# Spreading one-hots, keys and additions over the ticks of a two-layer graph network

### Which function is being tuned?

```python
# N = 3125 nodes, D = 256 features, E = 53125 edges sorted by dst
deg = max(segment_sum(ones, dst), 1); n_norm = deg ** -0.5
h = relu(layernorm(x))
# layer 0
agg = segment_sum(edge_weight[:, None] * h[src], dst)
y = agg + eps * h
y = relu(batchnorm(y @ w1.T)) @ w2.T * n_norm
x = x + relu(batchnorm(y)) + h
# layer 1
h = relu(layernorm(x))
msgs = where(rel == r, edge_nn(h[src], W_rel[r], b_rel[r]))      # r in (0, 1)
agg = segment_sum(msgs, dst)
gates = agg @ W_ih.T + b_ih + b_hh
i, f, g, o = split(gates)
hn = sigmoid(o) * tanh(sigmoid(i) * tanh(g))
out = x + mlp3(hn)
```

### What does the change do?

The one-hots of the gathered chunks are made one per tick, 14 chunks ahead, and no more 13 at a time at the end of a group; in layer 0 ScalarE weighs them one by one too. The registers with the 13 addresses of a round are loaded together ahead of the wait, and one addition takes all three planes where two did in layer 0. The keys of a build are made at ticks of their own (`KEYS_AT`, `KEYS0`), further ahead. The high and low halves of a tile's rows have three buffers in layer 0 and not two. Builds, applications and z blocks stand at other ticks: in layer 0 a round's first build comes six ticks behind the tick of the additions and not one, applications stand in every tick, and the z product comes four ticks, its output stage eight ticks behind its input stage.

```diff
-BUILD_AT = {rd * ROUND + 2 * w: rd * WR + w for rd in range(ROUNDS) for w in range(WR)}
-APPLY_AT = {rd * ROUND + 27 + t * 40 // 24: rd * T + t for rd in range(ROUNDS) for t in range(T)}
+BUILD_AT = {rd * ROUND + w * 5 // 2: rd * WR + w for rd in range(ROUNDS) for w in range(WR)}
+APPLY_AT = {rd * ROUND + 33 + t * 34 // 24: rd * T + t for rd in range(ROUNDS) for t in range(T)}
+AHEAD = 14
+KEYS_AT = {k - 3: q for k, q in BUILD_AT.items() if q % WR >= 2}
+KEYS_AT.update({rd * ROUND - 20 + 4 * w: rd * WR + w for rd in range(1, ROUNDS) for w in range(2)})
...
-BUILD0 = {AT0 + rd * SPAN0 + 2 * w: rd * WR + w for rd in range(ROUNDS) for w in range(WR)}
-APPLY0 = {AT0 + rd * SPAN0 + 27 + t * 37 // 24: rd * T + t for rd in range(ROUNDS) for t in range(T)}
+BUILD0 = {AT0 + rd * SPAN0 + 5 + w * 8 // 3: rd * WR + w for rd in range(ROUNDS) for w in range(WR)}
+APPLY0 = {AT0 + rd * SPAN0 + 40 + t: rd * T + t for rd in range(ROUNDS) for t in range(T)}
 ADD0 = {AT0 + rd * SPAN0 + SPAN0 - 1: rd for rd in range(ROUNDS)}
...
+KEYS0 = {k - 4: q for k, q in BUILD0.items() if q % WR >= 2}
+KEYS0.update({AT0 + rd * SPAN0 - 16 + 4 * w: rd * WR + w for rd in range(1, ROUNDS) for w in range(2)})
+KEYS0.update({AT0 - 3 + w: w for w in range(2)})
...
-        hhi, hlo = (sb(n, [P, 2, D], F32R) for n in ("hhi", "hlo"))
+        hhi, hlo = (sb(n, [P, 3, D], F32R) for n in ("hhi", "hlo"))
...
 # TensorE, layer 0
                     if k < TICKS and ordered:
+                        if k >= 2 * CH:
+                            pe.wait_ge(h_w, k - 2 * CH + 1)
                         products(k // CH % 2, k // CH // 2, 0, [k % CH], k < 2 * CH)
...
-                    if k in Z_AT:
-                        z_mm(Z_AT[k])
+                    if k - 4 in Z_AT:
+                        z_mm(Z_AT[k - 4])
...
 # TensorE, layer 1
+                        pe.wait_ge(h_1, k + 1)
                         products(k // CH % 2, TURNS + k // CH // 2, 1, [k % CH])
...
 # ScalarE, layer 0
+            def weigh(m):
+
+                act.wait_ge(h_oh, m - 2 * CH + 1)
+                k = m % (2 * CH)
+                act.activation(oh[:, k, :], ohb[:, k, :], ACT.Copy, scale=stw[:, m // CH % 2, m % CH:m % CH + 1]
+                               ).then_inc(h_w, 1)
...
-                if k == 2 * CH - 1:
-                    weigh(0, 1)
-                    weigh(1, 1)
-                if k > 2 * CH and k % CH == CH - 1 and k // CH + 2 < GG:
-                    weigh(k // CH % 2, k // CH // 2 + 1)
+                if 2 * CH <= k + AHEAD - 1 < TICKS:
+                    weigh(k + AHEAD - 1)
...
 # VectorE
+            def hot(m, layer):
+
+                g, c = divmod(m, CH)
+                if c == 0:
+                    dve.wait_ge(s_st[g % 2], layer * TURNS + g // 2 + 1)
+                to = oh if layer else ohb
+                dve.tensor_scalar(to[:, m % (2 * CH), :], iota[:, 0:P], st[:, g % 2, 2, c:c + 1].bitcast(F32), None,
+                                  ALU.is_equal).then_inc(h_1 if layer else h_oh, 1)
...
+            def load_bases(rd):
+                return [dve.value_load(dbase[0:1, n:n + 1], min_val=0, max_val=N - 1)
+                        for n in range(rd * WR, (rd + 1) * WR)]
+
             def add_round0(rd, group, ordered):
 
+                if ordered:
+                    bases = load_bases(rd)
                 dve.wait_ge(e_ap, (rd + 1) * T)
...
-                    base = dve.value_load(dbase[0:1, n:n + 1], min_val=0, max_val=N - 1)
                     dve.wait_ge(e_add, n)
-                    win = nodes3[:, 0:2, ds(base, W)]
-                    dve.tensor_tensor(win, win, sums[:, 0:2, w * W:(w + 1) * W], ALU.add)
-                    win = nodes3[:, 2, ds(base, W)]
-                    dve.tensor_tensor(win, win, ps[:, 7, w * W:(w + 1) * W], ALU.add).then_inc(e_add, 1)
+                    win = nodes3[:, :, ds(bases[w], W)]
+                    dve.tensor_tensor(win, win, sums[:, 0:3, w * W:(w + 1) * W], ALU.add).then_inc(e_add, 1)
...
-                    if k - 3 in Z_AT:
-                        z_out(Z_AT[k - 3])
+                    if k - 8 in Z_AT:
+                        z_out(Z_AT[k - 8])
```

More of the change, by code:

```diff
@@ L80 @@
 SPAN0, AT0 = 66, 30
-BUILD0 = {AT0 + rd * SPAN0 + 2 * w: rd * WR + w for rd in range(ROUNDS) for w in range(WR)}
-APPLY0 = {AT0 + rd * SPAN0 + 27 + t * 37 // 24: rd * T + t for rd in range(ROUNDS) for t in range(T)}
+BUILD0 = {AT0 + rd * SPAN0 + 5 + w * 8 // 3: rd * WR + w for rd in range(ROUNDS) for w in range(WR)}
+APPLY0 = {AT0 + rd * SPAN0 + 40 + t: rd * T + t for rd in range(ROUNDS) for t in range(T)}
 ADD0 = {AT0 + rd * SPAN0 + SPAN0 - 1: rd for rd in range(ROUNDS)}
-Z = ((0, 40), (1, 66), (2, 92), (3, 118), (4, 144), (12, 163), (5, 170), (6, 196), (7, 222), (13, 229),
-     (8, 248), (9, 274), (14, 295), (15, 298), (10, 302), (11, 313))
+KEYS0 = {k - 4: q for k, q in BUILD0.items() if q % WR >= 2}
+KEYS0.update({AT0 + rd * SPAN0 - 16 + 4 * w: rd * WR + w for rd in range(1, ROUNDS) for w in range(2)})
+KEYS0.update({AT0 - 3 + w: w for w in range(2)})
+Z = ((0, 40), (1, 66), (2, 92), (3, 118), (4, 144), (12, 164), (5, 170), (6, 196), (7, 222), (13, 230),
+     (8, 248), (9, 274), (14, 296), (15, 299), (10, 303), (11, 313))
 Z_AT = {tick: q for q, (_, tick) in enumerate(Z)}
@@ L295, in build @@
         s_st = [sem(f"s_st{h}") for h in range(2)]
-        s_oh = [sem(f"s_oh{h}") for h in range(2)]
+        h_oh, h_w, h_1 = sem("h_oh"), sem("h_w"), sem("h_1")
         s_slot = [sem(f"s_slot{k}") for k in range(2 * CH)]
@@ L323, in build @@
         e_w, s_xr = sem("e_w"), sem("s_xr")
-        s_ohb = [sem(f"s_ohb{h}") for h in range(2)]
         d_mt = [sem(f"d_mt{k}") for k in range(3)]
@@ L537, in products @@
                 if chunks[0] == 0:
-                    if not first:
-                        pe.wait_ge(s_oh[h], turn + 1)
                     pe.wait_ge(s_add[h], turn)
@@ L614, in apply0 @@
                     for k, (part, sel) in enumerate(((hhi, shi), (hlo, shi), (hhi, slo))):
-                        last = pe.matmul(ps[:, 6, h * SC:(h + 1) * SC], part[:, u % 2, cols], sel[:, t, :],
+                        last = pe.matmul(ps[:, 6, h * SC:(h + 1) * SC], part[:, u % 3, cols], sel[:, t, :],
                                          start=(t == 0 and h == 0 and k == 0), stop=(t == T - 1 and k == 2),
@@ L622, in layer0 @@
                 for k in range(END):
-                    if k == TICKS or (k in Z_AT and Z_AT[k] == 0):
+                    if k in Z_AT and Z_AT[k] == 0:
                         pe.wait_ge(s_late, 16)
                     if k < TICKS and ordered:
+                        if k >= 2 * CH:
+                            pe.wait_ge(h_w, k - 2 * CH + 1)
                         products(k // CH % 2, k // CH // 2, 0, [k % CH], k < 2 * CH)
@@ L901, in upper0 @@
             def upper0(u):
-                if u >= 2:
-                    act.wait_ge(e_ap, u - 1)
-                act.activation(hhi[:, u % 2, :], h0[:, u % T, :], ACT.Copy).then_inc(e_hh, 1)
+                if u >= 3:
+                    act.wait_ge(e_ap, u - 2)
+                act.activation(hhi[:, u % 3, :], h0[:, u % T, :], ACT.Copy).then_inc(e_hh, 1)
             def z_act(q):
@@ L919, in _ @@
                     upper0(APPLY0[k + 3])
-                if k + 2 in BUILD0:
+                if k in KEYS0:
                     for a in range(2):
-                        row_weights(2 * BUILD0[k + 2] + a)
+                        row_weights(2 * KEYS0[k] + a)
                 if k in BUILD0:
                     evict0(BUILD0[k])
-                if k in Z_AT:
-                    z_act(Z_AT[k])
-                if k == 2 * CH - 1:
-                    weigh(0, 1)
-                    weigh(1, 1)
-                if k > 2 * CH and k % CH == CH - 1 and k // CH + 2 < GG:
-                    weigh(k // CH % 2, k // CH // 2 + 1)
+                if k - 4 in Z_AT:
+                    z_act(Z_AT[k - 4])
+                if 2 * CH <= k + AHEAD - 1 < TICKS:
+                    weigh(k + AHEAD - 1)
             def bn_std(k):
@@ L1089, in _ @@
             free_at_first(dve, s_mtab, ms["st0"])
-            free_at_first(dve, s_oh[0], s_oh[1])
             def row_moments(k, var, tiles=slice(0, TB), lst=lst, lm=lm):
@@ L1177, in places @@
                 dve.wait_ge(s_st[h], turn + 1)
[L1178 to L1187, removed]
+                one_hots(h, layer, first)
+            def hot(m, layer):
[5 more added lines that the diff above has]
+                                  ALU.is_equal).then_inc(h_1 if layer else h_oh, 1)
             def normalise_raw(h):
@@ L1309, in lower0 @@
                 dve.wait_ge(e_hh, u + 1)
-                dve.tensor_tensor(hlo[:, u % 2, :], h0[:, u % T, :], hhi[:, u % 2, :].bitcast(F32), ALU.subtract
+                dve.tensor_tensor(hlo[:, u % 3, :], h0[:, u % T, :], hhi[:, u % 3, :].bitcast(F32), ALU.subtract
                                   ).then_inc(e_hl, 1)
+            def load_bases(rd):
```

(37 more changed lines are left out.)

### Where does the old version spend its time?

One profiled execution on the slowest core, in us unless ns is written; L12 is line 12 of the kernel. 1 busy time (PEld: TensorE's weight loads), 2 busy tenths in 40 slices (PEclk: granted clock), 3 DMA queues, 4 the chain that ended last, 5 costly groups with the idle time before them and its releaser, 6 DMA issues.

```text
span 1227.4 us, 18248 instructions
## 1 busy us (share of the span) xinstructions
PE 916.3 (75%) x6120; PEld 830.6 (68%) x6120; DVE 644.4 (52%) x2118; ACT 516.2 (42%) x1270; POOL 623.0 (51%) x632
## 2 busy tenths in 40 slices
PE   0558784687577847775769987897997999789775
PEld 0447774577466746675769975786796899679774
DVE  6478334734473436534765538455655654755321
ACT  5567423643364326532436643333432533343122
POOL 6175663565356534654000107777775667567640
PEclk9979887888787968987879998998998999899887
DMA  9132321232122211226001334674474377357420
GB/s 337 33 96 73 87 84 54 65 92 69 55 69 86 73 52 56 85 84 225 13 22 65 119 117 120 187 222 135 144 229 150 102 215 210 91 165 217 120 84 21
DMA packets 84697, 138.84 MB, mean 113 GB/s; under 512 B 12951, under 2 KB 64257, under 8 KB 84481
## 3 DMA queue, kind: packets, MB, share of 16 engines
q0 software_dynamic: 29952, 81.83, 22.4%
q1 hardware_dynamic: 54240, 55.72, 14.4%
q10 hardware_dynamic: 416, 0.17, 0.1%
HBM read 121.36 MB, written 16.31 MB: 112 GB/s over the span
## 4 chain that ended last, share of the span: by engine, by line
PE 50%; DVE 20%; ACT 12%; issue 6%; DVEq 5%; DMA 3%; POOL 2%; ACTq 0%; SPq 0%; POOLq 0%
PE ps L553 8%; PE ps L555 7%; ACT oh L880 5%; PE ps L775 5%; PE ps L615 5%; PE ps L756 5%; DVE ohb L1181 5%; PE ps L711 4%; PE ps L576 3%; PE ps L739 3%; PE ps L688 3%; POOL msg L480 2%; ACT h0t L1054 2%; ACT sel_t L1039 2%; DMA h0t<-message_table 2%
## 5 line engine op out<-in xcount | busy, mean ns | idle before, releaser
L480 POOL DMA_INDIRECT msg<-ln_table,st x286 | 277.1, 969 | 255.7 <-issue 171.2
L480 POOL DMA_INDIRECT msg<-message_table,st x312 | 314.7, 1009 | 170.4 <-issue 126.3
L553 PE MATMUL ps<-oh,msg 128*128 128x128 f32 x1248 | 272.9, 303 | 50.2 <-ACT msg L859 24.9
L553 PEld LDWEIGHTS ps<-oh,msg 128*128 128x128 f32 x1248 | 214.3, 206 | 64.0 <-issue 38.4
L555 PE MATMUL ps<-oh,msg 128*128 128x128 f32 x1248 | 256.5, 289 | 0.0
L555 PEld LDWEIGHTS ps<-oh,msg 128*128 128x128 f32 x1248 | 204.8, 206 | 0.0
L756 PE MATMUL ps<-sel_t,mhi 128*128 128x256 f32 x400 | 109.8, 307 | 13.8 <-DVE mlo L1566 12.7
L880 ACT ACTIVATE oh<-ohb,stw 128x128 f32<-128x128 bf16 x286 | 85.8, 387 | 79.2 <-DVE ohb L1181 79.2
L1310 DVE TENSOR_TENSOR hlo<-h,hhi 128x256 fp32r<-128x256 f32 x100 | 41.9, 424 | 138.3 <-ACT hhi L905 138.3
L1566 DVE TENSOR_TENSOR mlo<-h0t,mhi 128x512 fp32r<-128x512 f32 x100 | 68.9, 691 | 76.8 <-ACT mhi L1048 76.6
L1048 ACT ACTIVATE mhi<-h0t 128x512 fp32r<-128x512 f32 x100 | 63.1, 634 | 107.8 <-PE ps L756 77.6
(11 more groups left out here) (163 smaller groups left out, 1842.5 us busy)
## 6 DMA issues: line engine op xcount, KB each, us to landing
h0t<-message_table SPq DMA_DIRECT2D x100, 256.0 KB, 3.6
xh<-in_x SPq DMA_DIRECT2D x10, 640.0 KB, 8.2
message_table<-h SPq DMA_DIRECT2D x8, 640.0 KB, 4.1
msg<-message_table,st POOLq DMA_INDIRECT x312, 3.1
msg<-ln_table,st POOLq DMA_INDIRECT x286, 2.8
layer_out<-xh SPq DMA_DIRECT2D x5, 640.0 KB, 5.6
h0t<-layer_out SPq DMA_DIRECT2D x15, 200.0 KB
out<-h0t SPq DMA_DIRECT2D x15, 200.0 KB
```

Source lines behind the costliest of these rows:

```text
L480: pool.indirect_dma_start(msg[:, h * CH + c, :], None, table, bass.IndirectOffsetOnAxis(ap=st[:, h, row, c:c + 1], axis=0)).then_inc(s_slo ...
L553: pe.matmul(ps[:, h, 0:P], msg[:, k, 0:P], oh[:, k, :], start=(c == 0), stop=(c == CH - 1), skip_group_check=True)
```

### How fast was the old version?

| | |
|---|---|
| time, median of 3 runs | 1229.25 us (1225.89 to 1229.55) |
| the profiled execution | 1229.44 us, span 1227.4 us, mean granted clock 0.89 |
| TensorE (PE) busy | 916.3 us, 75% |
| VectorE (DVE) busy | 644.4 us, 52% |
| GpSimd (POOL) busy | 623.0 us, 51% |
| ScalarE (ACT) busy | 516.2 us, 42% |

### What was predicted before the run?

TensorE sets the order in layer 0 but idles a third of the time, waiting on bunched VectorE and ScalarE work. 1229 - 100 - 5 - 5 = 1119 us, stated as 1122 us; 1080 to 1170 us, 8 times in 10.

### Faster or slower?

The edit saved 12.1% of the run time.

The changed kernel takes 1080.0 us (1077.05 to 1082.82), against 1228.32 us for the kernel before in the same comparison: a ratio of 0.8794, with a 95% interval of 0.8765 to 0.8824. It is 148 us faster, where 107 us had been forecast.

What follows compares the result with a forecast made beforehand.

Steps and rivals of the forecast that it cites:

- its four largest waits there: Layer 0, TensorE on VectorE and ScalarE: z blocks 50.8 us, round-end additions 32.9, weighted keys 27.5, low halves 24.5.
- three quarters of these 135.7 us: Layer 0, about 50 to 570 us: 100 us of TensorE's waits on VectorE and ScalarE gained.
- a better clock: Layer 0: a clock nearer the second layer's 0.95 shortens the remaining products a little, 5 us.
- layer 1 another 5 us: Second layer, TensorE busy 88.44 us of 100: at most 58 us idle in some 500 us, 5 us gained.
- The 32.9 us for the additions at the end of a round: Layer 0: TensorE's wait for round-end additions, counted in the 135.7 us whose source was called bunched work.
- The row with 0.81: Layer 0, 300 to 400 us: TensorE busy 67.02 us of 100 at a granted clock of 0.81.
- The rival: Both layers: 0.15 us waits before 286 and 312 products (90 us), only round waits go (50 us); 1265 us; slower 0.06.

### Why was the prediction right in its direction and too small?

**What was forecast.** The prediction said that TensorE sets the order in layer 0 but stands idle for a third of it, that bunched one-hots are the source of its four largest waits there, that three quarters of these 135.7 us would go (100 us), that a better clock would give 5 us and layer 1 another 5 us: 1122 us, between 1080 and 1170 us (the terms add up to 1119 us). The time was 1080.0 us, on the lower bound of that range, so the range held only just. In the traces, 120.2 us of idle time and 34.1 us of busy time went from layer 0, and the rest grew by some 6 us.

**The mechanism was right for three of the four waits.** The main cause of the gain is that the one-hots of layer 0 are no longer made and scaled 13 at a time at the end of each group. With that spreading alone, the kernel before went from 1229.4 to 1104.6 us, 124.8 of the 148 us; with that alone undone, the changed kernel went from 1080.0 to 1183.4 us. In the trace of before, a burst put 2.65 us of VectorE and 3.90 us of ScalarE ahead of the small pieces that TensorE needs at once, and around one of them TensorE was idle for 6.5 us. With the spreading alone, TensorE's waits fell for z inputs from 62.3 to 21.2 us, for weighted keys from 27.5 to 5.6 us and for low halves from 24.5 to 0.7 us. Neither VectorE nor ScalarE was saturated (busy for 52.65 and 46.03 us of 100 between 300 and 400 us), and their work stayed nearly the same; its order changed. The Trainium skill ("Perfetto Trace Analysis", "Optimizing Scalar/DVE Operations") says that where these engines aren't saturated but cause bubbles on others, breaking up instructions may let work finish sooner. No run here breaks up an instruction: what was broken up is the sequence, and that alone gave 124.8 us.

**One wait had another source.** The 32.9 us for the additions at the end of a round were counted to the bunched one-hots too. With the one-hots alone spread they stayed, at 33.7 us. With the whole change they fell to 11.4 us, and with the rounds alone put back (builds and applications at their old ticks, addresses read one by one, 26 additions) they were 29.4 us again. The z input's wait also had a part of its own: with the whole change and only the z product back in the tick of its input, it was 48.4 us.

**Mis-sized: the clock, 5 us forecast, 34.1 us measured.** This is the largest miss. The prediction let the clock shorten the remaining products only "a little". The same 2654 matmuls up to the end of layer 0 kept TensorE busy for 390.27 us before and 356.17 us after, at a mean granted clock of 0.85 and 0.94. In the clock records of the two traces TensorE was busy at half rate for 109 us of these before and for 37 us after; half the difference is 36 us, so the clock accounts for the fall. It came with the spreading: with the one-hots alone spread TensorE was busy for 356.39 us, and with them alone by groups again for 391.06 us. Between 300 and 400 us the clock rose from 0.81 to 0.97. A wait of some microseconds cost twice: once by its length, and once in the matmuls behind it, which ran at half rate (a granted clock of 0.50 in the 3.1 us behind one wait, in which eight z products took 3.03 us). The row with 0.81 was in hand: TensorE's 67.02 us in 100, over the 520 us that were read, are some 350 us of busy time, and times the relative gap between 0.81 and the 0.95 of layer 1, 0.14 / 0.95, that gives an estimate of some 50 us at most.

**Mis-sized: the idle time, 100 us forecast, 120.2 us measured.** The waits were read up to 570 us only, while layer 0 ended at 602.7 us; the z wait is 62.3 us and not 50.8 us when it is read to the end of layer 0, and an 8.0 us wait for scaled one-hots was left out. Three quarters of the full 158.6 us would have been 119 us. The waits fell to 39.0 us, by 119.6 us: the share was right, the sum it was taken of was not. The share had no working behind it, so that it fits this well is in part luck.

**Wrong sign: layer 1, 5 us of gain forecast, some 5 us of cost found.** The loop of layer 1 took 484.0 us before and 489.8 us after. With layer 1 alone put back as it was, the changed kernel took 1077.6 us against 1080.0 us, which the scatter of the times can't tell apart; but from the end of layer 0 to the end of the kernel, the three traces without the change of layer 1 took 624.4 to 626.5 us and the five with it 628.9 to 630.9 us. Why spreading gains nothing here is argued and not shown: its one-hots aren't scaled by ScalarE, and TensorE was busy there for 88.44 of 100 us already.

**The rival.** The way to the other side was a wait of 0.15 us ahead of each of the 598 products, because one-hots now stand in every tick (some 1265 us; its terms give 1269 us). After the change, TensorE's waits in the loop of layer 0 have no row for one-hots at all, and in the loop of layer 1 they have one, of 0.9 us. Made 14 chunks ahead, the one-hots are hardly ever late in this kernel; with the z product back in its old tick three such waits stood behind layer 0, of 12.0 us in all.

**What stopped the gain.** The prediction named no floor, and there is one: GpSimd's gathers of the source rows. Before the change a gather came every 1.81 us, with waits between them; after it one comes every 1.28 us with hardly any wait, and the 286 of layer 0 start from 60.3 to 425.7 us of the 448.4 us that layer 0 takes. With two of the three products of each application left out (400 of 2654 matmuls, 26.7 us of TensorE's busy time), they started from 62.1 to 429.1 us, TensorE waited 43.6 us for gathered rows where it had waited 8.4 us, and the time moved only from 1080.0 to 1074.7 us. The smaller parts of the change also weigh less than the waits that they remove, since other waits shrink when one grows: the z product back in the tick of its input brought a 48.4 us wait and 18.8 us of time, and the rounds put back as they were a 29.4 us wait for additions and 10.6 us of time. How much of this comes from the gathers' pace is not shown.

### What carries over to other kernels?

When a helper engine is half idle and yet the main engine waits for many different things from it, look for a burst in its order: work that is needed late, done in one go ahead of work that is needed at once. Spread such work over the ticks before touching anything else, and count the matmuls behind each removed wait at the full clock as part of the gain. Then work out the pace of the next engine (here one gather every 1.28 us) before more work is taken off the main one, since it sets how much is left.

### What did the runs show that had not been expected?

The gathers' pace is not what their rows in the profile say. One shows 972 ns, but another 0.3 us of issue lies ahead of each (81.0 us for 270 of them). GpSimd is shown as busy for 76 us of 100, and 79 or 80 gathers in 100 us is nevertheless the most that it made in the loop of layer 0, with and without 400 of TensorE's matmuls. In none of the eight traces, of either layer, did 20 gathers in a row take less than 25.0 us, 1.25 us each. What fills the 0.3 us is not shown. An engine shown as three quarters busy can be the one that binds.

TensorE's work can't be summed from the durations of its matmuls either. The 400 that were left out have a mean duration of 281 ns, 112 us in all, and took 26.7 us off its busy time: the durations of matmuls that follow each other overlap.
